# Reordering the projection stage: two token blocks in turns, the short block beside block 2

## The edit

Blocks 0 and 1 now go in turns: the first four pairs of block 0, the first four of block 1, then tile by tile both blocks. Block 2 and the short block (number 4) go in turns, and block 3 comes last. The x chunks of the first two blocks are loaded ahead of the other loads; the key weights wait for the first chunk's statistics. Each block's q is stored in two halves of four tiles. k is copied in two parts, for the first 1536 tokens at step 21 and for the rest at step 39. Five of the eight casts of the down weights stay in the projection stage, three go to the main stage at steps 3, 5 and 7. There are now separate feature-major tiles for blocks 0, 1, 2 and 4, and steps of the chunks (SLOT) are new.

```diff
-ORDER = [*range(12), 17, 12, 13, 14, 15, 18, 19, 16, 20, 21, 22, 23, 24]
-SLOT = dict(zip(range(4, NCK), [2, 4, 6, 8, 10, 12, 14, 15, 17, 19, 20, 22, 23, 25, 26, 28, 29, 31, 32, 34, 35]))
+PAIRS = [(0, p) for p in range(4)] + [(1, p) for p in range(4)]
+PAIRS += [(tb, p) for p in range(4, 9) for tb in (0, 1)]
+PAIRS += [(tb, p) for p in range(9) for tb in (2, 4)]
+PAIRS += [(3, p) for p in range(9)]
+ORDER = [*range(12), 16, 17, 18, 19, 12, 13, 14, 15, 20, 21, 22, 23, 24]
+SLOT = dict(zip(range(4, NCK), [2, 3, 3, 3, 8, 9, 11, 12, 13, 15, 16, 17, 20, 24, 28, 32, 36, 38, 39, 41, 42]))
+VALUES_AT = {16: 0, 18: 1, 34: 2, 36: 4, 44: 3}
+STORE_Q_AT = {10: (0, 0), 11: (1, 0), 18: (0, 1), 19: (1, 1), 28: (2, 0), 29: (4, 0), 36: (2, 1), 37: (4, 1), 42: (3, 0)}
+CAST_WD_AT = {6: 0, 10: 1, 14: 2, 19: 3, 25: 4}
-STATS_AT = {SLOT[i] - 4: i for i in range(5, NCK)}
-SHIFT_AT = {p + 1: i for p, i in STATS_AT.items()}
-LOADX_AT = {max(SLOT[i] - 8, 0): i for i in range(7, NCK)}
+STATS_AT = by_step(lambda i: i - 3 if i < 8 else SLOT[i] - 3, range(4, NCK))
+SHIFT_AT = by_step(lambda i: min(i - 2, 4) if i < 8 else SLOT[i] - 2, range(4, NCK))
+LOADX_AT = by_step(lambda i: SLOT[i - 4] - 1, range(8, NCK))
...
-            xna_fm = [sb1(f"xna_fm{i}", [128, 8, 512], BF16) for i in range(2)]
+            xna_fm = [sb1(f"xna_fm{i}", [128, 8, 512], BF16) for i in range(3)]
+            xna_fm += [xna_fm[0], sb1("xna_fm4", [128, 8, 128], BF16)]
...
-                    e.dma_start(out=wk_sb[:].rearrange("p k n -> p (k n)"), in_=wk_f).then_inc(s_wk, 16)
+                    rsqrt(0)
+                    e.dma_start(out=wk_sb[:].rearrange("p k n -> p (k n)"), in_=wk_f).then_inc(s_wk, 16)
+                    rsqrt(1)
+                    rsqrt(2)
+                    load_wq(0)
+                    rsqrt(3)
+                    load_wq(1)
...
                     for i in range(4):
                         load_x(i)
-                        if i == 1:
-                            load_tab(0)
+                    load_tab(0)
+                    for i in range(4, 8):
+                        load_x(i)
+                    load_tab(1)
...
-                        if pp == 31:
-                            copy_k(0, 0, 2048, 3)
-                    copy_k(1, 2048, AW, 4)
-                    store_q(NTB - 1)
+                        if pp == 21:
+                            copy_k(0, 0, 1536, IDX[2, 0])
+                        if pp == 39:
+                            copy_k(1, 1536, AW, IDX[3, 0])
+                    for i in range(2):
+                        e.wait_ge(s_kc[i], 16 * 8)
+                        for tb in (2, 4):
+                            e.wait_ge(s_qs[tb][i], 16 * 2)
+                    store_q(3, 1)
...
+                        if s in (3, 5, 7):
+                            cast_wd(e, 5 + (s - 3) // 2)
```

More of the change, by code:

```diff
@@ L33, with by_step @@
 NCK = ACH + 8
-ORDER = [*range(12), 17, 12, 13, 14, 15, 18, 19, 16, 20, 21, 22, 23, 24]
-SLOT = dict(zip(range(4, NCK), [2, 4, 6, 8, 10, 12, 14, 15, 17, 19, 20, 22, 23, 25, 26, 28, 29, 31, 32, 34, 35]))
-NEED = [max(ORDER.index(c) for c in range(t0 // 128, (t0 + tn) // 128)) + 1 for t0, tn in TB]
-NPS = 8
-NPP = 9 * NTB
+NPS = 8
+PAIRS = [(0, p) for p in range(4)] + [(1, p) for p in range(4)]
+PAIRS += [(tb, p) for p in range(4, 9) for tb in (0, 1)]
+PAIRS += [(tb, p) for p in range(9) for tb in (2, 4)]
+PAIRS += [(3, p) for p in range(9)]
+NPP = len(PAIRS)
+IDX = {pair: pp for pp, pair in enumerate(PAIRS)}
+ORDER = [*range(12), 16, 17, 18, 19, 12, 13, 14, 15, 20, 21, 22, 23, 24]
+SLOT = dict(zip(range(4, NCK), [2, 3, 3, 3, 8, 9, 11, 12, 13, 15, 16, 17, 20, 24, 28, 32, 36, 38, 39, 41, 42]))
+NEED = [max(ORDER.index(c) for c in range(t0 // 128, (t0 + tn) // 128)) + 1 for t0, tn in TB]
+VALUES_AT = {16: 0, 18: 1, 34: 2, 36: 4, 44: 3}
+VALUE_ORDER = list(VALUES_AT.values())
+EVICT_V_AFTER = {14: 0, 15: 1, 19: 2, 20: 4}
+STORE_Q_AT = {10: (0, 0), 11: (1, 0), 18: (0, 1), 19: (1, 1), 28: (2, 0), 29: (4, 0), 36: (2, 1), 37: (4, 1), 42: (3, 0)}
+CAST_WD_AT = {6: 0, 10: 1, 14: 2, 19: 3, 25: 4}
 NWB = 3
 NWD = 3
-STATS_AT = {SLOT[i] - 4: i for i in range(5, NCK)}
-SHIFT_AT = {p + 1: i for p, i in STATS_AT.items()}
-XT_AT = {p: i for i, p in SLOT.items()}
-LOADX_AT = {max(SLOT[i] - 8, 0): i for i in range(7, NCK)}
-assert len(LOADX_AT) == NCK - 7
+def by_step(f, items):
+    at = {}
+    for i in items:
+        at.setdefault(f(i), []).append(i)
+    return at
+XT_AT = by_step(lambda i: SLOT[i], range(4, NCK))
+STATS_AT = by_step(lambda i: i - 3 if i < 8 else SLOT[i] - 3, range(4, NCK))
+SHIFT_AT = by_step(lambda i: min(i - 2, 4) if i < 8 else SLOT[i] - 2, range(4, NCK))
+LOADX_AT = by_step(lambda i: SLOT[i - 4] - 1, range(8, NCK))
 NM = 48
@@ L110, in value_step @@
     return combine_step(4 * qd + 3) + 2
[L113 to L122, removed]
+RECIP_AT = by_step(recip_step, range(NU // 2))
+COMBINE_AT = by_step(combine_step, range(NU))
 VALUE_AT = {value_step(qd): qd for qd in range(NU // 4)}
@@ L187, in build_nc @@
         s_bc = mksem("s_bc")
-        s_qs = [mksem(f"s_qs{i}") for i in range(NTB)]
+        s_qs = [[mksem(f"s_qs{i}{j}") for j in range(2)] for i in range(NTB)]
         s_cv = [mksem(f"s_cv{i}") for i in range(24)]
@@ L191, in build_nc, with cast_wd @@
         s_qb = [mksem(f"s_qb{i}") for i in range(2)]
+        def cast_wd(e, ct):
+            e.dma_start(out=scr_wd[ct * 128:(ct + 1) * 128, :],
+                        in_=wd_i[ct * 128:(ct + 1) * 128, :]).then_inc(s_pd[ct], 16)
         def load_q(e, b):
-            e.wait_ge(s_qs[min(b // 4, NTB - 1)], 16 * 2)
+            for part in range(2):
+                e.wait_ge(s_qs[min(b // 4, NTB - 1)][part], 16 * 2)
             for hh in range(2):
@@ L235, in build_nc @@
             rst = [[sb1(f"rst{i}{h}", [128, 4, NPS, 128], BF16) for h in range(2)] for i in range(2)]
+            rst += [rst[0], rst[1], [sb1(f"rst4{h}", [128, 1, NPS, 128], BF16) for h in range(2)]]
             kst = [sb1(f"kst{h}", [128, AW], BF16) for h in range(2)]
@@ L270, in chunk_dst @@
                 j = c % 4 if c < ACH else c - ACH
-                buf = xna_fm[(c // 4) % 2] if c < ACH else xn_fm
+                buf = xna_fm[c // 4] if c < ACH else xn_fm
                 return buf[:, :, j * 128:j * 128 + 128]
@@ L292, in _ @@
                     e.wait_ge(s_const, 1)
[L293 to L298, removed]
+                    rsqrt(0)
[5 more added lines that the diff above has]
+                    load_wq(1)
                     for pp in range(NPP):
-                        tb, p = divmod(pp, 9)
+                        tb, p = PAIRS[pp]
                         t0, tn = TB[tb]
[L302 to L305, removed]
+                        for i in STATS_AT.get(pp, []):
+                            rsqrt(i)
+                        if pp % 2 == 0 and pp // 2 + 2 < NPS:
+                            load_wq(pp // 2 + 2)
                         if pp == 5:
                             e.dma_start(out=wv_sb[:].rearrange("p k n -> p (k n)"), in_=wv_f).then_inc(s_wv, 16)
[L308 to L313, removed]
+                        if pp == 9:
+                            e.wait_ge(s_bo, 16)
+                            e.tensor_scalar(bcol[:], bo_sb[:], C_DOWN, None, ALU.mult).then_inc(s_bc, 1)
+                        if pp in CAST_WD_AT:
+                            cast_wd(e, CAST_WD_AT[pp])
+                        if pp in (39, 41, 43):
+                            m = (pp - 39) // 2
                             e.dma_start(out=wgut[m][:].rearrange("p k n -> p (k n)"),
@@ L319, in _ @@
                         else:
-                            d1 = rst[tb % 2][0][:, 0:tn // 128, p - 1, :]
-                            d2 = rst[tb % 2][1][:, 0:tn // 128, p - 1, :]
+                            d1 = rst[tb][0][:, 0:tn // 128, p - 1, :]
+                            d2 = rst[tb][1][:, 0:tn // 128, p - 1, :]
                             cut = lambda a: a[:, 0:tn].rearrange("p (j t) -> p j t", t=128)
-                            if p == 1 and tb >= 2:
-                                e.wait_ge(s_qs[tb - 2], 16 * 2)
+                            if tb in (2, 3) and p % 4 == 1:
+                                e.wait_ge(s_qs[tb - 2][p // 4], 16 * 2)
                         e.wait_ge(s_r1, pp + 1)
@@ L340, in load_tab, with store_q @@
                         e.dma_start(out=sin_sb[tb][:], in_=tsin[:, t0:t0 + tn]).then_inc(s_tab[tb], 16)
-                    def store_q(tb):
+                    def store_q(tb, part):
                         b0, n = TB[tb][0] // 128, TB[tb][1] // 128
-                        e.wait_ge(s_q1, 9 * tb + 9)
-                        e.wait_ge(s_q2, 9 * tb + 9)
+                        e.wait_ge(s_q1, IDX[tb, 4 * part + 4] + 1)
+                        e.wait_ge(s_q2, IDX[tb, 4 * part + 4] + 1)
                         for half in range(2):
-                            e.dma_start(out=scr_q[b0:b0 + n, half].rearrange("j r x -> r j x"),
```

(95 more changed lines are left out.)

## The computation

```python
xn = layernorm(x)                       # x: (2, 16384, 1024) f32
q1, q2 = xn @ Wq1, xn @ Wq2             # 16 heads of 64
k1, k2, v = xn @ Wk1, xn @ Wk2, xn @ Wv # 2 groups of 64
q, k = rope(q), rope(k)
# windows of 256 tokens, stride 128; lam is one number from lq, lk
a = softmax(q1 k1 / 8) @ v - lam * softmax(q2 k2 / 8) @ v   # per window
s = a.reshape(B, nw * 256, E)[:, :L] @ Wout + bout
g = silu((silu(xn @ wg.T) * (xn @ wu.T)) @ wd.T)   # int weights / 127
return x + s * g
```

## Baseline

| what | before |
|---|---|
| time, median of 3 runs | 1527.76 us (1526.79 to 1528.85) |
| the profiled execution's own time | 1536.35 us |
| its span, slowest core | 1534.8 us |
| spans of the eight cores | 1497.3 to 1534.8 us |
| PE busy over the span | 1431.6 us (93%) |
| DVE, ACT, POOL busy | 975.1, 778.5, 748.6 us |
| DMA mean rate | 162 GB/s, 248.73 MB |

### Its profile

The page is one execution under the profiler, slowest core; times in us unless marked ns, Lnnn a source line. Parts: engine busy times, 40 slices in busy tenths (PEclk is TensorE's granted clock), DMA queues, the critical chain, the costliest instruction groups (busy, mean ns, idle before and its releaser), DMA issues.

```text
span 1534.8 us, 27499 instructions; the slowest of 8 cores (1497.3 to 1534.8 us)
## 1 busy us (share of the span) xinstructions
PE 1431.6 (93%) x7458; PEld 608.3 (40%) x7458; DVE 975.1 (64%) x1805; ACT 778.5 (51%) x2446; POOL 748.6 (49%) x688
## 2 busy tenths in 40 slices
PE   3898989795988889999999999999999999999998
PEld 1454544332433333444444444444444444444443
DVE  4797857563765556777765557777755477777221
ACT  2223336453655555666654446666644466666110
POOL 2676745452545546445544545445455455445211
PEclk9999999897999999999999999999999999999999
DMA  7889959999958877734459985444589954543553
GB/s 187 185 176 209 187 164 161 186 177 130 196 146 170 214 183 193 157 94 109 104 134 231 250 243 138 104 109 94 128 214 250 268 121 117 118 100 64 161 180 129
DMA packets 232104, 248.73 MB, mean 162 GB/s; under 512 B 172945, under 2 KB 173202, under 8 KB 231698
## 3 DMA queue, kind: packets, MB, share of 16 engines
q1 hardware_dynamic: 225442, 220.99, 59.2%
q0 software_dynamic: 6512, 25.99, 12.1%
HBM read 193.66 MB, written 44.56 MB: 155 GB/s over the span
## 4 chain that ended last, share of the span: by engine, by line
PE 70%; DVE 5%; DMA 4%; issue 3%; ACT 2%; POOL 2%; SPq 1%; DVEq 0%; POOLq 0%; ACTq 0%
PE ps_f L856 19%; PE ps_f L827 19%; PE ps_f L836 18%; PE ps_m L890 7%; PE ps_s L797 5%; DMA dT_sb<-d_sb 4%; PE ps_m L876 2%; DVE negm L919 2%; ACT p_sb L1003 1%; POOL p_sb L668 1%; SPq L732 1%; ACT tnh L1031 1%; DVE u_sb L950 1%; DVE g_sb L941 1%; DVE d_sb L932 0%
## 5 line engine op out<-in xcount | busy, mean ns | idle before, releaser
L1003 ACT ACTIVATE p_sb<-ps_s,negm 128x256 bf16<-128x256 f32 x1024 | 475.8, 474 | 338.4 <-DVE negm L919 295.8
L668 POOL TENSOR_TENSOR p_sb<-p_sb,rl 128x1024 bf16<-128x1024 bf16 x256 | 479.0, 1892 | 19.3 <-POOL rl L662 1.3
L919 DVE TENSOR_REDUCE negm<-ps_s 128x2 f32<-128x512 f32 x512 | 328.1, 682 | 82.4 <-PE ps_s L797 82.2
L827 PE MATMUL ps_f<-xn_fm,wgut 128*128 128x512 bf16 x1536 | 371.5, 385 | 0.0
L836 PE MATMUL ps_f<-xn_fm,wgut 128*128 128x512 bf16 x1536 | 365.1, 381 | 0.0
L856 PE MATMUL ps_f<-h_sb,wd_sb 128*128 128x512 bf16 x1536 | 351.7, 384 | 0.0
L662 POOL TENSOR_TENSOR rl<-rz,lamc 128x8 f32<-128x8 f32 x128 | 26.5, 207 | 504.1 <-DVE rz L926 504.1
L1031 ACT ACTIVATE tnh<-ps_f,zbias 128x512 f32<-128x512 f32 x256 | 175.4, 685 | 187.2 <-PE ps_f L856 181.4
L950 DVE SCALAR_TENSOR_TENSOR u_sb<-tnh,ps_f 128x512 bf16<-128x512 f32 x192 | 132.0, 688 | 163.0 <-ACT tnh L1031 163.0
L836 PEld LDWEIGHTS ps_f<-xn_fm,wgut 128*128 128x128 bf16 x1536 | 151.2, 98 | 184.1 <-issue 5.1
L856 PEld LDWEIGHTS ps_f<-h_sb,wd_sb 128*128 128x128 bf16 x1536 | 146.5, 99 | 185.0 <-issue 22.9
(11 more groups left out here) (74 smaller groups left out, 869.0 us busy)
## 6 DMA issues: line engine op xcount, KB each, us to landing
wd_sb<-scr_wd SPq DMA_DIRECT2D x64, 768.0 KB, 5.8
wgut<-scr_gu SPq DMA_DIRECT2D x72, 512.0 KB, 3.7
xw<-x_res SPq DMA_DIRECT2D x64, 256.0 KB, 4.6
out<-xw SPq DMA_DIRECT2D x64, 256.0 KB, 4.1
wgut<-wgu_i POOLq DMA_DIRECT2D x24, 512.0 KB, 7.6
scr_gu<-wgut SPq DMA_DIRECT2D x24, 512.0 KB, 6.2
xc<-x_ffn SPq DMA_DIRECT2D x24, 512.0 KB, 3.8
xa_f<-x_attn SPq DMA_DIRECT2D x17, 512.0 KB, 8.2
```

Of the source, the lines that this page charges most:

```text
L668: e.tensor_tensor(p4, p4, rl[:, (u // 2) % 4, i:i + 4].unsqueeze(2).to_broadcast([128, 4, 256]), ALU.mult).then_inc(s_sc, 1)
L827: ins = e.matmul(ps_f[gate_use(i) % 3][:], wgut[w % NWB][:, k, :], half_of(xn_fm[:, k, :], hf), start=(k == 0), stop=(k == 7))
L919: e.tensor_reduce(negm[:, u % 4, 2 * h:2 * h + 2], ps_s[(2 * u + h) % 3][:], AX.X, ALU.max, negate=True).then_inc(s_mx, 1)
L1003: ins = e.activation(p_sb[u % 4][:, h, p, :], ps_s[(2 * u + h) % 3][:, p, :], AF.Exp, bias=negm[:, u % 4, i:i + 1], scale=1.0, accum_out=z ...
```

## Forecast, written ahead of the run

It took TensorE's waits for ropes, statistics and transposed tiles to decide: projection -9 - 3 - 4 + 9 + 10 + 2 = +5 us, plus 0 to 6 us for moved casts, giving 1532 us, range 1520 to 1543.

## On the chip

Slower: a run takes 2.3% more time than it did.

The changed kernel is slower: the ratio to the kernel before is 1.0234, 95% interval 1.0209 to 1.0259, with 1561.56 and 1563.04 us against a median of 1527.28 us before. Two more runs of the changed kernel, 1582.39 and 1694.34 us, in which the cores of one die had a lower granted clock and ran longer, are left out of the comparison, as such runs are of every kernel here.

What follows compares the result with a forecast made beforehand.

Steps and rivals of the forecast that it cites:

- the price of these casts: Main stage: three weight casts moved in, where TensorE already waits 27.1 us for transposed tiles; 0 to 6 us more.
- The start: Start of the projection stage: first four x tiles come ahead of the key weights; some 4 us of 28.40 removed.
- The turns of block 2 with the short block: Projection stage: a 0.9 us short pair doesn't hide 2.8 us of rope; nine turns add 9 us net.
- The hole before block 1: First pair of block 1: chunk 7 gets statistics behind the fourth pair's rope; 8 us added, 10 with a cold pair.
- The wait of 6.68 us and the pair at half clock before block 3: Projection stage, before block 3: the empty time and cold half pair go, with its second half some 9 us removed.
- The predicted sum for the projection stage: Stage before the first score matmul at 205 us: -9 - 3 - 4 + 9 + 10 + 2 = +5 us.
- the wait that was ahead of block 1: Projection stage, before block 1: the kernel before has 3.10 us there, counted as removed, -3 us.
- a last wait ahead of the main stage: End of the projection stage: a full pair's rope and adds end it, so the tail grows by 2 us.

Runs made afterwards that it cites:

- the early statistics: Changed kernel with statistics, shift and transposes of chunks 4 to 7 one step earlier; alone, ratio 1.0199 (1.0110 to 1.0288) to the kernel before.

## Review

### Why the prediction was right in its direction and wrong in its size

The prediction said slower, 1532 us, with a range up to 1543. The kernel takes 1562 us. The main cause is the three casts of down weights that the change moved into the main stage: moved alone in the old kernel they made it 1.31% slower (interval 0.67% to 1.95%, 20 us), and put back alone in the changed kernel they took the loss from 2.34% to 0.90%.

- The step that failed most was the price of these casts, put at 0 to 6 us. The mechanism was named: TensorE waits in the main stage for tiles that the DMA transposes, and more DMA work delays them. The size was off by more than three times. The main stage grew by 18.6 us on the median core, and these waits by 16.3 us on the mean core (13.0 to 29.3 us); with the casts put back both returned nearly to where they had been (3.1 and 3.9 us above). Each cast reads 1.5 MB and writes 0.75 MB; they were issued 8 us apart, where the transposes had begun and the gate casts were running. On the slowest core the transposes then took a median of 8.7 us to land instead of 5.8, the gate casts 9.5 instead of 7.3, and the longest piece of the chain that ended last, among the casts, is a transpose 23.69 us in flight. The prediction should have read the DMA share of the following stretches, 1.04 to 1.25 from 245 to 345 us in the kernel before: it leaves hardly any room for three casts to drain. Room there was at the end of the changed projection stage, where the share from 160 to 200 us is 0.34. The Trainium skill says in "DMA: Bandwidth & Descriptors", section "Issuing engines are not separate DMA queues", that DMAs run on the same 16 engines and interleave whichever engine issued them. The trace agrees: casts issued by GpSimd lengthen transposes issued by SyncE from 5.8 to 8.7 us on the slowest cores, and from 5.5 to 7.3 us on the middle one of eight.
- The start was seen right in kind: the first projection matmul came 8.4 us earlier on the slowest cores, at 20.01 instead of 28.40 us, and 7.1 us on the median core; 4 us had been predicted.
- The turns of block 2 with the short block, in which a full and a short pair alternate, cost what was predicted. In the prediction about 2 us of idle TensorE a turn, less what fills it, gave +9 us. They made the two blocks take 58.1 us together; run one after the other they took 49.8, and the main stage then began 7.3 us earlier. That is 8.3 us by the two blocks' time and 7.3 us by the start of the main stage.
- The hole before block 1, the second block of 512 tokens, was predicted at 8 us, 10 with the pair behind it at half clock. The trace has 10.1 us from the transpose before it to the first matmul of block 1, of which 2.0 are transposes, and the pair behind it is some 2 us longer than at full clock: 8.1 us, some 10 with the pair. An edge that was overlooked is the 2.90 us before the pair ahead of it, whose chunk stood behind a rope as well.
- The wait of 6.68 us and the pair at half clock before block 3 did go, as predicted, but the 9 us were not won. It had been a wait for a late token chunk, and one of 7.81 us with such a pair came at 113 us instead: a load issued beside a weight tile and a cast took 21 us to land. On the mean core the one was 6.3 us and the other 6.2. With all casts moved to the later half of the projection stage this wait went from there and came back as 11.38 us at 187 us, and the kernel was no faster. So the step "this wait is removed" failed: the load on the DMA that makes a chunk late was only moved.
- The predicted sum for the projection stage was +5 us; it was +15.6 on the median core. The difference is mainly that chunk wait, counted as -9 and worth nothing. The rest is read from the traces and was not tried alone: some 5 us in the first blocks, where the statistics of a chunk stand in almost every step of VectorE and TensorE waits 0.3 to 1.9 us for a rope (such short waits came to 2.8 us before); the 2.9 us overlooked; and a last wait ahead of the main stage that grew by 1.0 us where 2 had been predicted. With -7 for the start, -3 for the wait that was ahead of block 1, +10 for the new hole and +8 for the turns this makes about +15.

What stays open: with the casts out of the main stage, the turns undone and the early statistics, the projection stage still ends 9 us later than before the change, and VectorE's waits for loads are 14.3 us on the mean core where the kernel before has 7.9. From 40 to 80 us the DMA moved 202 GB/s before the change and 115 after it; the loads left over run later, beside the casts. Whether the bytes set the length of that stage was not shown, as no run went without the casts. In the changed kernel they don't bind its end, where the DMA share is 0.34.

### What to carry to other kernels

A transfer that nobody waits for isn't free where others are in flight: before moving one into another stage, read there the DMA share over the stretch that follows it and the time to landing of the transfers that are waited for. A wait for a load that goes at one place can come back at another as long as the bytes stay the same, as it did here. Two pieces of work taken in turns should be about equally long, or the longer dependent work (here a rope of 2.8 us beside a matmul pair of 0.9) stands bare between them.

### What the hardware showed that was not expected

The transposes of SyncE, 128 KB each from SBUF to SBUF, waited with casts from DRAM to DRAM that GpSimd issued (1.5 MB in, 0.75 MB out), and not only behind one another. The middle value of the eight cores' median times to landing is 5.5 us before, 7.3 and 7.0 us beside the casts, and 6.0 us with the casts elsewhere. The three casts themselves took a median of 11.7 to 14.4 us on six cores of the changed kernel, and 12.0 to 14.1 us on seven cores of the old kernel with the same three moved; single cores had 22.8 to 29.3 us, the slowest core of the second kernel among them.
